# Half of a weight transfer moved ahead on SP's queue in a fused decoder layer: packed down weights asked for after attention's last transposes

## The chip, the cores and the metric

The kernel runs on all 8 cores of one Trainium2 chip. The batch of 16 is cut into 8 pairs, each core computes the whole layer for its 2 batch entries, and no core reads what another wrote. The time of a run is device microseconds of the slowest core. Differences of about 0.3% (1.35 us here) are what a measurement of this kernel can tell from no change.

## What is computed

One post-norm decoder layer for x of 16 x 256 x 512:

```
x = layernorm(x + attn(x))      # gated attention, 16 heads: L2-normed q, k, v; squared ReLU scores;
                                #   out = tanh_norm(aggregate) * tanh(silu(gate)) * exp(ls_hws);  out @ Wo
x = layernorm(x + gamma * xattn(x, ctx))   # keys = values = ctx, 4 units a core of 128 x 512; softmax over 512 columns
x = layernorm(x + rms(ffn(x)))  # w_gu, w_down stored as 4-bit digits with scales per group of 128:
                                #   h = silu(x w_gate) * (x w_up);  y = h w_down;  y / rms(y)
```

The feed-forward weights come packed: `down_packed` holds eight 4-bit digits in each 32-bit word, `down_scales` one half-precision factor for each of 11 groups and 512 outputs. The kernel takes the digits out on VectorE, multiplies them by the scales, and splits the products into a high and a low half-precision part.

## The kernel before

Three phases share one instruction stream on each engine: gated attention in 8 steps, cross-attention over 4 units of 16 slots, and the feed-forward over 22 tiles. The order is written out by hand: the cross-attention's slots 0 to 23 are placed in the gaps of attention's tail (`TAIL_TENSOR`, `TAIL_VECTOR`, `TAIL_GPSIMD`), later slots follow one another, and the steps of taking the weights apart stand in slots of their own (`DECODE_SLOTS`). Every engine runs its own list in order and waits on semaphores.

All transfers of the kernel are issued by SyncE (SP), one after the other, on one queue (q1 of the page). In the stretch that matters SP's list is: gate and up weights (`load_gate_up`, L1114), the stacks of units 0 and 1 (`stack_x`, L1368, 12 transfers of 32 KB a unit), two rows of maxima of unit 0 (`maxima_row`, L1381, 2 KB each), a wait until attention's last residual is added (`s_z`), then `load_down`: two transfers of 352 KB for the packed down weights (L1119, 64 partitions each) and one of 1408 KB for the down scales (L1121, the same 11 KB written to all 128 partitions); after it the first maxima row of unit 1, the stack of unit 2 (into the tile `r_gate`), the second row of unit 1, the stack of unit 3, and the rest.

A maxima row is the negated row maximum of a pair of heads. VectorE finds it (L1626), PE transposes it (L1412), ScalarE rounds it (`m16`, L1535, tile `c_m`), and SP copies it as a 97th row below the stacked x parts. The second score product of cross-attention, `scores_T` (L1424), reads that row; for heads of unit u, pair p it waits for `s_mrow`. A unit's first score product, `scores` (L1403), reads its stack and waits for the stack's transfers. In PE's order slot 29 begins unit 1's `scores_T`, and slot 32 begins unit 2's `scores` on `r_gate`; `weigh` (L1441 to L1447) multiplies the weights by the values.

The packed down weights land in the region `r_out`. Until then it holds attention's aggregate and its gated output in two parts, which `transpose_o` (L435) reads on PE; the semaphore `s_tro` counts those transposes, 2 for each of 8 steps. The scales land in `r_wo`, which attention's last output projection (L450) reads until `s_z` counts up. VectorE first reads the packed words in slot 38 (L1175 on `r_out`), and the scales in slot 46 (L1195 on `r_wo`).

Of the kernel before, what the change touches and what calls it, by code (L numbers as in the profile page):

```python
# [85 lines left out]
def attention_phase(nc, mem, xs, ident, ident16, x, w_qg, w_kv, w_o, ls_iaw, ls_hws, fw):  # L86
# [11 lines left out]
    TT = T // P  # L98
# [14 lines left out]
    def sem(name):  # L113
        return mem.sem("a_" + name)
# [82 lines left out]
    s_silu = sem("silu_done")  # L197
# [8 lines left out]
    s_tqk = sem("qk_transposed")  # L206
# [6 lines left out]
    s_ags = sem("aggregate_squares")  # L213
# [11 lines left out]
    s_tro = sem("output_transposed")  # L225
    s_oT = sem("oT_ready")
# [17 lines left out]
    S = len(ORDER)  # L244
# [796 lines left out]

    phase = Phase(sync, tensor, scalar, gpsimd, vector)
    phase.S, phase.TT, phase.z_all = S, TT, TT * RESIDUALS[S]
    phase.s_tqk, phase.s_silu, phase.s_ags, phase.s_oT = s_tqk, s_silu, s_ags, s_oT
    phase.s_z, phase.s_x1, phase.s_wlo, phase.stages = s_z, s_x1, s_wlo, len(ALL_STAGES)
    return phase

# [1 line left out]
class FfnWeights:  # L1049
# [67 lines left out]
    def load_down(self, sp):  # L1117
        for half in range(2):
            sp.dma_start(self.dn_pk[half * P // 2:(half + 1) * P // 2], self.down_packed.rearrange("j b c -> b j c")  # L1119
                         ).then_inc(self.s_dpk, 16)  # L1120
        sp.dma_start(self.dn_scale, self.down_scales.rearrange("(a j) o -> a j o", a=1).broadcast_to([P, self.J, self.D])  # L1121
                     ).then_inc(self.s_dsc, 16)

# [1017 lines left out]
def decoder_layer(nc, x, ctx, w_qg, w_kv, w_o, ls_iaw, ls_hws, gamma, gate_up_packed, gate_up_scales, down_packed,  # L2141
                  down_scales, out):
    B, T, D = x.shape
    TT = T // P
    UNITS = B * TT

    with ExitStack() as stack:
        mem = Memory(nc, stack)
        xs = mem.sb("xs", [P, B, TT, D])
        ident, ident16 = mem.sb("ident", [P, P]), mem.sb("ident16", [P, P], F16)  # L2150
        fw = FfnWeights(nc, mem, ident16, gate_up_packed, gate_up_scales, down_packed, down_scales)
        attention = attention_phase(nc, mem, xs, ident, ident16, x, w_qg, w_kv, w_o, ls_iaw, ls_hws, fw)
        cross = cross_phase(nc, mem, xs, ident, fw, attention, ctx.rearrange("b (u p) d -> (b u) p d", p=P), gamma)
        ffn = ffn_phase(nc, mem, xs, ident, fw, cross, out.rearrange("b t d -> (b t) d"))
        block = stack.enter_context(nc.Block())
        S = attention.S
# [29 lines left out]
        @block.sync  # L2186
        def _(sp):
            load_gamma, load_ctx, stack_ctx, stack_x, maxima_row = cross.sync(sp)
            asides = [lambda: (load_ctx(0), load_ctx(1)), load_gamma, lambda: stack_ctx(0),
                      lambda: (load_ctx(2), stack_ctx(1)), lambda: load_ctx(3), lambda: stack_ctx(2), lambda: stack_ctx(3)]  # L2190
            attention.sync(sp, asides)

            sp.wait_ge(attention.s_wlo, attention.stages)
            fw.load_gate_up(sp)
            stack_x(0)
            stack_x(1)
            maxima_row(0, 0)
            maxima_row(0, 1)
            sp.wait_ge(attention.s_z, attention.z_all)
            fw.load_down(sp)  # L2200
            maxima_row(1, 0)
            stack_x(2)
            maxima_row(1, 1)
            stack_x(3)
            for u in range(2, UNITS):
                maxima_row(u, 0)
                maxima_row(u, 1)
            ffn.sync(sp)
# [120 lines left out]
```

## Time and profile before

| | |
|---|---|
| median of 3 runs | 449.88 us (448.82, 449.88, 450.06) |
| profiled execution, its own time | 451.37 us |
| span of its slowest core (core 4) | 449.6 us |
| spans of cores 0 to 7 | 444.2, 444.2, 448.5, 444.2, 449.6, 444.2, 444.6, 448.7 us |
| busy on core 4 | PE 401.1, VectorE 361.7, ScalarE 280.9, GpSimd 232.5 us |
| transfers of core 4 | 27.18 MB, mean 60 GB/s |

A span is the time from a core's first to its last instruction; the profiled execution's own time is 1.8 us above the longest span. The page, the waits, the chain and the timelines are those of core 4 unless another core is named; times in them are microseconds from that core's own first instruction. PE's rows overlap: a matmul's row is longer than the distance to the next one, since matmuls are pipelined. A row of the timeline may stand for several instructions ("x2"): it then spans from the first one's start to the last one's end.

### The profile page before, as it was taken

To read this page: it belongs to the slowest core of one execution; us is meant where nothing else is said; L and a number is where in the kernel's file an instruction comes from. 1 tells how busy PE (TensorE), PEld (TensorE's weight loads), DVE (VectorE), ACT (ScalarE), POOL (GpSimd) and SP (SyncE) were. 2 spreads that over 40 slices of the span, in tenths; PEclk is the share of its full clock that TensorE was granted. 3 is DMA by queue.
4 is the path that set the end of the run, shared out by engine and by line. 5 is a ranking of instruction groups with operands and counts; after the bars stand their busy time and mean duration, and the time that the engine had idled before them with its cause. 6 is when DMAs were issued, how large, how long until landed. Compare 5 with 4: busy or idle time off the path is not lost.

```text
span 449.6 us, 7210 instructions; the slowest of 8 cores (444.2 to 449.6 us)
## 1 busy us (share of the span) xinstructions
PE 401.1 (89%) x2388; PEld 216.5 (48%) x2388; DVE 361.7 (80%) x740; ACT 280.9 (62%) x609; POOL 232.5 (52%) x265
## 2 busy tenths in 40 slices
PE   1999999999899799999996789699988999999782
PEld 1354654545455355564564333143434547656440
DVE  1589799888988877776889978579999687878994
ACT  2585987584695573747354157367768797757651
POOL 9435353444443434444535045435756996657762
PEclk9999999999999999999999999699999999999998
DMA  8960432542506313105001007100000000000001
GB/s 201 305 164 1 99 103 58 153 117 72 148 17 165 82 47 75 34 0 126 5 0 49 23 0 172 59 24 12 2 0 1 1 0 1 3 0 1 24 26 47
DMA packets 15665, 27.18 MB, mean 60 GB/s; under 512 B 2824, under 2 KB 7304, under 8 KB 15500
## 3 DMA queue, kind: packets, MB, share of 16 engines
q1 hardware_dynamic: 15628, 26.72, 22.2%
q8 instruction: 19, 0.31, 0.3%
q14 instruction: 18, 0.15, 0.1%
HBM read 22.50 MB, written 1.05 MB: 52 GB/s over the span
## 4 chain that ended last, share of the span: by engine, by line
PE 46%; DVE 29%; ACT 10%; issue 6%; POOL 5%; DMA 3%; POOLq 0%; SPq 0%; ACTq 0%; DVEq 0%
PE bank L367 13%; PE bank L450 6%; PE bank L342 4%; PE bank L1447 4%; PE bank L415 3%; DVE r_w L770 3%; PE bank L1828 3%; PE bank L1403 2%; DVE c_mx L1626 2%; PE bank L1424 2%; DMA xs<-in_x 2%; POOL a_rno L717 2%; PE bank L1841 2%; DVE r_wo L770 2%; ACT r_wo L1883 2%
## 5 line engine op out<-in xcount | busy, mean ns | idle before, releaser
L367 PE MATMUL bank<-r_w,r_x_parts 128*128 128x512 f16 x504 | 115.9, 379 | 2.3 <-DVE r_w L770 2.3
L717 POOL TENSOR_TENSOR a_rno<-a_ssq,a_neg_half 128x8 f32<-128x8 f32 (+1 forms) x32 | 48.1, 1504 | 66.7 <-DVE a_ssq L796 66.4
L367 PEld LDWEIGHTS bank<-r_w,r_x_parts 128*128 128x128 f16 x504 | 47.4, 98 | 54.8 <-DVE r_w L770 3.3
L1596 POOL TENSOR_TENSOR r_v<-r_scores,r_v 128x512 f16<-128x512 f32 x32 | 39.2, 1230 | 50.3 <-ACT r_scores L1523 50.0
L1626 DVE TENSOR_REDUCE c_mx<-bank 128x1 f32<-128x512 f32 x64 | 43.0, 683 | 12.3 <-PE bank L1403 12.0
L1828 PE MATMUL bank<-r_ctx,r_w 128*128 128x256 f16 x352 | 45.7, 272 | 6.5 <-DVE r_wo L2012 4.9
L450 PE MATMUL bank<-r_wo,r_out_t 128*128 128x512 f16 x192 | 43.8, 379 | 1.5 <-DVE r_out_t L787 1.4
L1523 ACT ACTIVATE r_scores<-bank 128x512 f32<-128x512 f32 x64 | 37.9, 598 | 10.3 <-PE bank L1424 10.1
L1828 PEld LDWEIGHTS bank<-r_ctx,r_w 128*128 128x128 f16 x352 | 32.6, 98 | 23.4 <-issue 11.4
L770 DVE SCALAR_TENSOR_TENSOR r_w<-r_stage,r_w 128x256 f16<-128x256 f32 (+1 forms) x56 | 31.4, 616 | 8.8 <-ACT r_w L553 8.6
L724 POOL TENSOR_TENSOR a_ari<-a_ass,a_neg_half 128x4 f32<-128x4 f32 x16 | 19.4, 1215 | 29.6 <-DVE a_ass L823 29.6
L1447 PE MATMUL bank<-r_scores,c_vT 128*128 128x512 f32 x64 | 33.4, 602 | 0.0
L415 PE MATMUL bank<-r_v,r_scores 128*128 128x128 f32 x256 | 31.8, 277 | 0.4 <-ACT r_scores L592 0.4
L732 POOL TENSOR_TENSOR r_gate<-r_gate,a_acc 128x512 f32<-128x512 f32 x16 | 17.9, 1118 | 26.0 <-DVE a_acc L836 26.0
L553 ACT ACTIVATE r_w<-r_stage 128x256 f16<-128x256 f32 (+1 forms) x56 | 25.9, 540 | 8.6 <-DMA r_stage<-in_w_qg 5.2
L415 PEld LDWEIGHTS bank<-r_v,r_scores 128*128 128x128 f32 x256 | 30.3, 192 | 1.9 <-ACT r_scores L592 0.8
L450 PEld LDWEIGHTS bank<-r_wo,r_out_t 128*128 128x128 f16 x192 | 18.4, 97 | 24.1 <-DVE r_out_t L787 2.7
L564 ACT ACTIVATE r_raw<-bank 128x512 f32<-128x512 f32 x30 | 18.4, 613 | 18.5 <-DVE r_qk L815 13.8
L1522 ACT ACTIVATE r_v<-bank 128x512 f16<-128x512 f32 x32 | 19.1, 596 | 17.1 <-PE bank L1424 17.1
L793 DVE TENSOR_REDUCE a_ssq<-r_squares 128x8 f32<-128x512 f32 (+1 forms) x32 | 21.8, 680 | 6.5 <-ACT r_squares L572 6.4
L2012 DVE SCALAR_TENSOR_TENSOR r_wo<-bank,gu_scale,r_wo 128x256 f32<-128x256 f32 x44 | 19.7, 477 | 6.5 <-ACT r_wo L1883 6.0
L2012 DVE SCALAR_TENSOR_TENSOR r_stage<-bank,gu_scale,r_stage 128x256 f32<-128x256 f32 x43 | 19.4, 478 | 6.6 <-ACT r_stage L1883 6.0
(179 smaller groups left out, 865.1 us busy)
## 6 DMA issues: line engine op xcount, KB each, us to landing
r_stage<-in_w_qg SPq DMA_DIRECT2D x14, 384.0 KB, 4.9
r_stage<-in_w_kv SPq DMA_DIRECT2D x14, 384.0 KB, 5.3
r_stage<-in_w_o SPq DMA_DIRECT2D x16, 256.0 KB, 2.8
r_stacks<-r_ctx SPq DMA_DIRECT2D x48, 32.0 KB, 1.9
r_stage<-in_gate_up_packed SPq DMA_DIRECT2D x2, 704.0 KB, 8.7
r_wo<-in_down_scales SPq DMA_DIRECT2D x1, 1408.0 KB, 14.1
xs<-in_x SPq DMA_DIRECT2D x2, 512.0 KB, 11.5
r_ctx<-in_ctx SPq DMA_DIRECT2D x4, 256.0 KB, 5.8
```

The source lines that it names most:

```text
L367: ins = nc.tensor.matmul(pp[t][:], xT[a][:, kt, b * T + t * P:b * T + (t + 1) * P], w[k % 2][:, c, kt, kind * 512:(kind + 1) * 512], start ...
L415: ins = nc.tensor.matmul(value_bank(a, pair)[:, it, e, :], att[:, pair, e, jt * T + it * P:jt * T + (it + 1) * P], v_n[:, a % 2, jt, h * D ...
L450: ins = nc.tensor.matmul(y[t][:], oT[:, op, h, t * P:(t + 1) * P], wo[k % 2][:, wp, h, :], start=(begins and h == 0 and n == 0), stop=(END ...
L553: ins = nc.scalar.activation(dst[HI], src, ACT.Copy, scale=WS)
L717: nc.gpsimd.tensor_tensor(r, ssq[:, j, 0:heads], neg_half[:, 0:heads], ALU.pow).then_inc(s_pow, 1)
L770: ins = nc.vector.scalar_tensor_tensor(out=dst[LO], in0=src, scalar=WS, in1=dst[HI], op0=ALU.mult, op1=ALU.subtract)
L1447: ins = nc.tensor.matmul(bank[:], vT[:, u, lt - LTS, h, :], wgt[:, h % 2, lt, :], start=first, stop=last)
L1523: nc.scalar.activation(wgt[:, h % 2, lt, :], scoreT[j % 2][:], ACT.Exp, scale=SCALE).then_inc(s_exp, 1)
L1596: nc.gpsimd.tensor_tensor(w_lo[:, n % W_RING, :], wgt[:, h % 2, lt, :], w_hi[:, n % W_RING, :], ALU.subtract).then_inc(s_wlo, 1)
L1626: nc.vector.tensor_reduce(mx[:, u % 2, j:j + 1], score[j % 2][:], AXX, ALU.max, negate=True).then_inc(s_mx, 1)
L1828: ins = nc.tensor.matmul(bank[:, e * TB:(e + 1) * TB], fw.w_gu[:, h, g, j * P:(j + 1) * P], xT[:, c, g, b * TB:(b + 1) * TB], start=(c == ...
L2012: nc.vector.scalar_tensor_tensor(out=half, in0=z_bank(m)[:, TB:2 * TB], scalar=fw.gu_scale[:, h, n % J, g:g + 1], in1=half, op0=ALU.mult, ...
```

## The change

The load of the down weights is cut in two. The packed weights are now asked for right after the first maxima row of unit 0, behind a wait for all 16 of attention's output transposes. The scales keep the place that the whole load had, behind `s_z` and ahead of unit 1's first row. The second maxima row of unit 0 now stands behind the packed weights. No transfer is added or changed in size, and no compute engine's list changes.

```
--- before.py
+++ after.py
@@ -1041,7 +1041,7 @@
 
     phase = Phase(sync, tensor, scalar, gpsimd, vector)
     phase.S, phase.TT, phase.z_all = S, TT, TT * RESIDUALS[S]
-    phase.s_tqk, phase.s_silu, phase.s_ags, phase.s_oT = s_tqk, s_silu, s_ags, s_oT
+    phase.s_tqk, phase.s_silu, phase.s_ags, phase.s_oT, phase.s_tro = s_tqk, s_silu, s_ags, s_oT, s_tro
     phase.s_z, phase.s_x1, phase.s_wlo, phase.stages = s_z, s_x1, s_wlo, len(ALL_STAGES)
     return phase
 
@@ -1118,6 +1118,8 @@
         for half in range(2):
             sp.dma_start(self.dn_pk[half * P // 2:(half + 1) * P // 2], self.down_packed.rearrange("j b c -> b j c")
                          ).then_inc(self.s_dpk, 16)
+
+    def load_down_scales(self, sp):
         sp.dma_start(self.dn_scale, self.down_scales.rearrange("(a j) o -> a j o", a=1).broadcast_to([P, self.J, self.D])
                      ).then_inc(self.s_dsc, 16)
 
@@ -2195,9 +2197,11 @@
             stack_x(0)
             stack_x(1)
             maxima_row(0, 0)
+            sp.wait_ge(attention.s_tro, TT * S)
+            fw.load_down(sp)
             maxima_row(0, 1)
             sp.wait_ge(attention.s_z, attention.z_all)
-            fw.load_down(sp)
+            fw.load_down_scales(sp)
             maxima_row(1, 0)
             stack_x(2)
             maxima_row(1, 1)
```

## Rows read from the trace of the kernel before

**Rows 1.** Spans of the cores, us from first to last instruction, and mean granted TensorE clock.

```profile
core 1: 444.2 us, clock 0.992
...
core 2: 448.5 us, clock 0.987
...
core 4: 449.6 us, clock 0.988
...
core 5: 444.2 us, clock 0.994
...
core 7: 448.7 us, clock 0.987
```

**Rows 2.** Waits of core 4, 250:350: waiter, releaser, total us, times, longest us.

```profile
PE bank L1424 <- DMA r_qk<-c_m: 3.4, 1, 3.4
```

**Rows 3.** Timeline of PE, core 4: start, us, line, operation, tiles, count, [idle before, releaser].

```profile
281.61 0.39 PE L1403 MATMUL bank<-r_stacks,r_qk 96*128 96x512 f16 x1
...
285.39 0.61 PE L1424 MATMUL bank<-r_qk,r_stacks 97*128 97x512 f16 x1 [3.39 <-DMA r_qk<-c_m]
...
292.02 0.38 PE L1403 MATMUL bank<-r_stacks,r_gate 96*128 96x512 f16 x1
```

**Rows 4.** Stretch 285.3:292 of core 4: PE, PEld, DVE, ACT, POOL busy, PEclk, DMA share, GB/s.

```profile
285.30:292.00 6.70, 6.61 (x13) 1.87 (x14) 2.31 (x4) 2.77 (x5) 2.31 (x2) 0.51 0.12 32
```

**Rows 5.** Timeline of SP's transfers, core 4, 250:312.

```profile
256.35 13.27 SPq L1381 DMA_DIRECT2D r_raw<-c_m  x2
...
269.67 1.40 SPq L1119 DMA_DIRECT2D r_out<-in_down_packed  x2
...
271.11 0.64 SPq L1121 DMA_DIRECT2D r_wo<-in_down_scales  x1
...
279.58 0.71 SPq L1381 DMA_DIRECT2D r_qk<-c_m  x1
```

**Rows 6.** Tile in_down_packed, core 4: us from issue to landing of its two transfers.

```profile
DMA to landing us min/median/max: 4.8/8.1/11.4
```

**Rows 7.** Tile in_down_scales, core 4: us from issue to landing of its one transfer.

```profile
DMA to landing us min/median/max: 14.1/14.1/14.1
```

**Rows 8.** Timeline of PE, core 5, the same place.

```profile
283.01 0.39 PE L1424 MATMUL bank<-r_qk,r_stacks 97*128 97x512 f16 x1 [1.53 <-DMA r_qk<-c_m]
...
286.68 0.38 PE L1403 MATMUL bank<-r_stacks,r_gate 96*128 96x512 f16 x1
```

**Rows 9.** Timeline of PE, core 2, the same place.

```profile
285.72 0.39 PE L1424 MATMUL bank<-r_qk,r_stacks 97*128 97x512 f16 x1 [2.96 <-DMA r_qk<-c_m]
```

**Rows 10.** Timeline of SP's transfers, core 1: the row of unit 1's first pair.

```profile
280.06 0.71 SPq L1381 DMA_DIRECT2D r_qk<-c_m  x1
```

**Rows 11.** Timeline of PE, core 1, the same place.

```profile
282.41 0.38 PE L1424 MATMUL bank<-r_qk,r_stacks 97*128 97x512 f16 x1
...
286.41 0.38 PE L1403 MATMUL bank<-r_stacks,r_gate 96*128 96x512 f16 x1
```

**Rows 12.** Timeline of PE, core 0, the first product on unit 2's stack.

```profile
286.70 0.38 PE L1403 MATMUL bank<-r_stacks,r_gate 96*128 96x512 f16 x1 [0.45 <-DMA r_gate<-r_ctx]
```

**Rows 13.** Timeline of SP's transfers, core 7: the row of unit 1's first pair.

```profile
280.43 0.71 SPq L1381 DMA_DIRECT2D r_qk<-c_m  x1
```

**Rows 14.** Timeline of PE, core 4: the last transposes of attention's output.

```profile
254.33 0.62 PE L435 MATMUL bank<-ident,r_out 128*128 128x128 f16 x8 [0.57 <-DVE r_out_t L787]
```

**Rows 15.** Stretch 257:269 of core 4, columns as in rows 4.

```profile
257.00:269.00 12.00, 10.34 (x46) 4.30 (x45) 9.02 (x20) 6.09 (x12) 4.24 (x5) 1.00 0.00 0
```

**Rows 16.** Timeline of DVE, core 4: first use of the packed weights and of the scales.

```profile
302.71 0.61 DVE L1175 TENSOR_SCALAR r_w<-r_out,to_low 128x512 uint16<-128x512 uint16 x2
...
313.17 1.77 DVE L1195 SCALAR_TENSOR_TENSOR r_stage<-r_w,r_wo 128x1024 f32<-128x1024 f16 x1
```

**Rows 17.** Tile in_gate_up_packed, core 4: us from issue to landing of its two transfers.

```profile
DMA to landing us min/median/max: 7.5/8.7/9.8
```

**Rows 18.** Tile in_down_scales, core 6: us from issue to landing.

```profile
DMA to landing us min/median/max: 11.4/11.4/11.4
```

More of the change, by code:

```diff
@@ L1043, in attention_phase @@
     phase.S, phase.TT, phase.z_all = S, TT, TT * RESIDUALS[S]
-    phase.s_tqk, phase.s_silu, phase.s_ags, phase.s_oT = s_tqk, s_silu, s_ags, s_oT
+    phase.s_tqk, phase.s_silu, phase.s_ags, phase.s_oT, phase.s_tro = s_tqk, s_silu, s_ags, s_oT, s_tro
     phase.s_z, phase.s_x1, phase.s_wlo, phase.stages = s_z, s_x1, s_wlo, len(ALL_STAGES)
@@ L1120, in load_down, with load_down_scales @@
                          ).then_inc(self.s_dpk, 16)
+    def load_down_scales(self, sp):
         sp.dma_start(self.dn_scale, self.down_scales.rearrange("(a j) o -> a j o", a=1).broadcast_to([P, self.J, self.D])
@@ L2197, in _ @@
             maxima_row(0, 0)
+            sp.wait_ge(attention.s_tro, TT * S)
+            fw.load_down(sp)
             maxima_row(0, 1)
             sp.wait_ge(attention.s_z, attention.z_all)
-            fw.load_down(sp)
+            fw.load_down_scales(sp)
             maxima_row(1, 0)
```

## The prediction

> **What bounds the kernel now.** I read the cores' spans first, because the time is that of the slowest core [rows 1]. They don't scatter, they fall in two groups: cores 1 and 5 end at 444.2 us, cores 2, 4 and 7 at 448.5 to 449.6, with a lower mean clock. So in this execution the slowest core lost about 5 us that others running the same list did not lose. The waits of the slowest core name a candidate: PE waits once, 3.4 us, for a transfer into `r_qk` out of `c_m`, that is a maxima row [rows 2]. PE's timeline puts it in place: unit 1's first `scores_T` (L1424) starts at 285.39 after 3.39 us of idleness, so PE stood ready at 282.00 [rows 3]. From there to the first product on unit 2's stack at 292.02 are 6.63 us, and the granted clock of that stretch is 0.51, so almost all of it ran at 1.2 GHz and not at 2.4 [rows 3, 4]. PE had done nothing for 3.4 us when the clock fell.
>
> Why the row is late stands in SP's list [rows 5]. It was issued at 279.58, when ScalarE had rounded the maxima, on the queue in which the down weights had been asked for at 269.67 and the scales at 271.11. The packed halves landed up to 11.4 us after their issue, thus not before about 281 [rows 6], the scales at 271.11 + 14.1 = 285.2 [rows 7], and 0.2 us later PE went on. The row is held by the big transfers in front of it.
>
> The other cores show what the same place costs without that. On core 5 PE waits 1.53 us there, and the same instructions, L1424 to the first on `r_gate`, take 286.68 - 283.01 = 3.67 us, at full clock [rows 8]. Core 2 waits 2.96 us [rows 9] and ends among the slow ones. On core 1 the row is issued at 280.06 and read at 282.41 [rows 10, 11]: no more than 2.35 us after its issue. From the first product on `r_gate` to the end are 449.6 - 292.02 = 157.6 us on core 4, 444.2 - 286.68 = 157.5 on core 5 and 444.2 - 286.41 = 157.8 on core 1 [rows 1, 3, 8, 11]. What is lost or won ahead of that product reaches the end in full.
>
> **The change, part by part.** *The new wait.* SP comes to it after unit 0's first row, issued at 256.35. That row needs maxima which PE transposes behind attention's last output transposes, and these began at 254.33 and took 0.62 us [rows 5, 14]. The wait is met when SP arrives: 0. If it weren't, the second row of unit 0 would stand behind it, and nothing else that is urgent.
>
> *The packed halves, moved.* They take 1.40 us of SP, now from about 257.06 to 258.46. Behind them stands only unit 0's second row, issued at 256.35 + 13.27 - 0.65 = about 268.97 in any case, because SP waits there for ScalarE [rows 5]. So 10 us of SP's idleness hide the issue: 0. The queue is empty in that stretch: DMA share 0.00 from 257 to 269 [rows 15]. The slowest half took 11.4 us beside the scales [rows 6]; even so it is down at about 269.1, when the row comes. Without cover the row would wait as unit 1's does now, which is a rival below. An earlier landing gives nothing itself: VectorE first reads the packed words at 302.71, some 21 us after they land now [rows 16].
>
> *The scales, left in place.* SP reaches them 1.4 us earlier, at 269.67, and nothing is in front of them. No row shows this transfer alone. From above: as slow as on core 4 now, 14.1 us, which puts them down at 283.8 [rows 7]; the shortest seen behind the packed halves is 11.4 us, which gives 281.1 [rows 18]. From below I take the nearest like transfer: the gate and up weights, as many bytes in two pieces, land 7.5 and 9.8 us after their issues [rows 17]. With issues half of SP's 1.40 us apart that is 10.5 us at the most for all, landing by 280.2. I take 10 us, which is 279.7: this transfer is the nearest in size and has no other big one in front of it. They are read at 313.17 [rows 16], so their own date matters to nobody; only what they hold back does.
>
> The Trainium skill, page "DMA: Bandwidth & Descriptors", section "Anatomy of one DMA — SWDGE (gpsimd) path", fits a transfer as 2.0 us plus its bytes over 436 GB/s. By that the scales' 1.44 MB would be an estimate of 5.3 us, landing at 275.0, though the fit is for GpSimd's path and no run here shows such a speed; the rows' 10 us decide, and by either the row is clear.
>
> *The row of unit 1.* It is still issued at 279.58. If the scales are down it lands within core 1's 2.35 us, at 281.93, and PE is ready at 282.00. On core 4 this saves the 3.39 us of waiting, and with it the fall of the clock, 6.63 - 3.67 = 2.96 us.
>
> *What is late next.* The stack of unit 2, issued behind the row. On core 0, where the row was in time, PE waits 0.45 us for it [rows 12]. I take 0.45 as given back at worst and 0 at best.
>
> **The sum.** Core 4: 3.39 + 2.96 - 0.45 = 5.9 us, to 443.7. But the time is that of the slowest core, and then this is another one. Core 7 issues the row latest of those shown, at 280.43 [rows 13]. From the row's issue to the first product on `r_gate` is 6.35 us on core 1, 6.80 with the wait for the stack. So core 7 gets there at 286.8 to 287.2 and ends 157.6 us later, at 444.4 to 444.8. The slowest span falls from 449.6 to about 444.6, by 5.0 us. The profiled execution's own time is 451.37, 1.8 above its span, and would become 446.4. The median shown is 1.5 us below that execution; taking the 5.0 us off it gives 444.9, but its slowest core may have lost less than this one's. I take the middle, 445.6, with 444.3 to 447.0 as this case's own range.
>
> **The rivals.** *The scales alone still hold the row.* The Trainium skill says on the same page, section "Queues, rings and completion order", that each engine takes its descriptors in ring order and that a transfer's semaphore is raised only after every earlier write from that engine. By that rule it is of no matter which big transfer was moved, only when the last one in front of the row ends. Core 4's row, released 0.2 us behind the scales, agrees. Here it would mean: at 11.4 to 14.1 us the scales end at 281.1 to 283.8, against 282.00 when PE is ready, a wait of 0 to 1.8 us on some core. Core 5 paid 1.53 us and kept its clock; so this costs up to 1.8 us more than the forecast, 447.4. For it: no core shows this transfer faster than 11.4 us. Against it: each of those shared the queue with the packed halves. [...]
>
> *The change does not do what it says.* The row may be late for a reason of its own, for instance that a transfer of 2 KB out of eight partitions is slow in itself, and fall beside the scales' landing by accident. Then cores keep waiting 3 us and the time stays at 449.9. Against it: core 1's row took 2.35 us at the most.
>
> *Slower: unit 0's second row is held by the packed halves.* It is now behind 704 KB on the one queue. If these take more than 14 us (landing after 271, 2 us behind the row's issue), PE waits in slot 21 as it does now in slot 29: at core 4's price 3.39 + 2.96 = 6.3 us, against 5.0 won, so 451.2. For it: the slowest half needed 11.4 us. Against it: that was with twice as many bytes of scales beside it, and now nothing is.
>
> **How the numbers follow.** Forecast 0.72 (445.6), scales hold the row 0.15 (447.4), nothing changes 0.08 (449.9), slower 0.05 (451.2). A measurement of this kernel tells 0.3% or 1.35 us from no change, so faster is below 448.5: all of the forecast and most of the second case, 0.83; within the bound 0.12; slower 0.05. The range runs from 443.9, a little below the median less 5.0 us, up to 449.0, where the second case has lost most of its gain.
>
> **What would show it.** Right: the packed halves issued near 257 and landed before 269; the scales issued near 269.7 and landed near 279.7; PE's wait ahead of unit 1's first L1424 under 0.5 us on all cores; no fall of the clock between 282 and 292; all eight spans within 444 to 445. Wrong: a wait of 1 us or more for `r_qk<-c_m`, a new wait in slot 21 for `r_raw<-c_m`, or spans still in two groups though that wait is gone, which would mean that what parts the cores lies elsewhere.

## The result: the wait is gone on every core, and the time falls by 0.7%

The changed kernel takes 446.38 us (median of six runs, 445.83 to 446.58), the kernel before, run beside it, 449.88 (median of five, 448.55 to 451.12). The ratio is 0.9933, with a 95% interval of 0.9906 to 0.996: faster, by 3.5 us between the medians and by 3.0 us after the ratio. Medians and ratios in this document leave out executions of 462 us and more, in which cores of a die ran at a lower granted clock (0.94 or less where it is on record), among them all the first runs of four experiments. The profiled execution of the changed kernel took 446.58 us, 1.8 above its longest span, as the one of before.

The spans of the changed kernel first (core, us from the first to the last instruction, mean granted clock). They answer to [rows 1]:

```profile
core 0: 443.8 us, clock 0.995
core 1: 444.8 us, clock 0.992
...
core 4: 443.2 us, clock 0.994
...
core 7: 444.6 us, clock 0.992
```

Core 4 was the slowest and has lost 6.4 us; core 1, which had not waited for its row, now sets the end. All eight lie between 443.2 and 444.8 us.

Core 1 is the one to read, since it ends last. SP's transfers on it (start, us, line, operation, tiles, count), answering to [rows 5, 10]:

```profile
257.46 0.71 SPq L1383 DMA_DIRECT2D r_raw<-c_m  x1
258.22 1.39 SPq L1119 DMA_DIRECT2D r_out<-in_down_packed  x2
270.08 0.69 SPq L1383 DMA_DIRECT2D r_raw<-c_m  x1
270.82 0.55 SPq L1123 DMA_DIRECT2D r_wo<-in_down_scales  x1
...
280.69 0.69 SPq L1383 DMA_DIRECT2D r_qk<-c_m  x1
```

The landing of the packed halves on the changed kernel's core 1, then of the scales on the same core (us from issue to landing), answering to [rows 6, 7]:

```profile
DMA to landing us min/median/max: 5.4/5.7/6.0
```

```profile
DMA to landing us min/median/max: 6.6/6.6/6.6
```

The packed halves are down near 265, 5 us before the next row is issued. The scales are down at 270.82 + 6.6 = 277.4, 3.3 us before unit 1's row is issued at 280.69. Over all cores the halves need 3.9 to 6.0 us and the scales 6.2 to 7.1.

PE's timeline of the changed kernel's core 1 (start, us, line, operation, tiles, count, idle before in brackets), answering to [rows 3, 11]; the change moves line 1424 to 1426 and 1403 to 1405:

```profile
282.72 0.39 PE L1405 MATMUL bank<-r_stacks,r_qk 96*128 96x512 f16 x1
283.03 0.38 PE L1426 MATMUL bank<-r_qk,r_stacks 97*128 97x512 f16 x1
...
287.24 0.38 PE L1405 MATMUL bank<-r_stacks,r_gate 96*128 96x512 f16 x1 [0.26 <-DMA r_gate<-r_ctx]
```

The row is read 283.03 - 280.69 = 2.34 us after its issue, and no idle time stands in front of it. In the lists of PE's waits no core has an entry for `r_qk<-c_m` any more. What is left in this place is the wait for unit 2's stack: 0.21 to 0.27 us on cores 0, 1, 2, 3 and 5, none on the others.

Three stretches of core 1, and one of core 0 (stretch, us, busy time of PE, PEld, DVE, ACT and POOL, granted clock, DMA share, GB/s); the first two answer to [rows 15, 4]:

```profile
257.00:269.00 12.00, 10.24 (x47) 4.13 (x45) 9.61 (x21) 5.96 (x11) 3.69 (x4) 1.00 0.28 60
285.30:292.00 6.70, 6.41 (x23) 2.46 (x23) 6.70 (x12) 5.34 (x12) 2.74 (x3) 1.00 0.14 36
242.00:246.00 4.00, 3.24 (x9) 1.28 (x10) 2.63 (x9) 0.41 (x2) 2.18 (x2) 0.64 0.15 39
```

```profile
242.00:246.00 4.00, 3.21 (x21) 1.62 (x22) 3.46 (x11) 0.41 (x2) 2.03 (x3) 1.00 0.17 41
```

Where the queue had been empty it now moves 60 GB/s, and PE's work there (10.24 us) is what it was on core 4 before (10.34). From 285.3 to 292 the granted clock is 1.00, thus 2.4 GHz, where core 4 had 0.51. Core 1 loses its clock in another place, from 242 to 246. PE's timeline there, core 1 and then core 0 of the changed kernel:

```profile
242.76 3.69 PE L450 MATMUL bank<-r_wo,r_out_t 128*128 128x512 f16 x9 [0.79 <-DVE r_out_t L787]
```

```profile
243.36 2.12 PE L450 MATMUL bank<-r_wo,r_out_t 128*128 128x512 f16 x9 [0.79 <-DVE r_out_t L787]
```

The same nine matmuls take 1.57 us more. Cores 1, 3 and 7, with a clock of 0.992, have this fall and end at 444.3 to 444.8; the other five have none there and end at 443.2 to 443.8. Before the change cores 0, 1, 2 and 7 had it too, below the larger loss.

### The profile page after: what moved, and what is told of

It reads as the page before. It is cut to its first block, busy times and chain, and to the rows that moved or that the text cites. A ratio compares the mean times of both kernels' runs of the same rounds, so it can differ in the third digit from the quotient of the medians.

```text
span 444.8 us, 7210 instructions; the slowest of 8 cores (443.2 to 444.8 us)
## 1 busy us (share of the span) xinstructions
PE 399.6 (90%) x2388; PEld 216.4 (49%) x2388; DVE 361.5 (81%) x740; ACT 280.5 (63%) x609; POOL 232.4 (52%) x265
## 4 chain that ended last, share of the span: by engine, by line
PE 45%; DVE 29%; ACT 10%; POOL 6%; issue 6%; DMA 2%; POOLq 0%; SPq 0%; ACTq 0%; DVEq 0%
PE bank L367 13%; PE bank L450 7%; PE bank L342 4%; PE bank L1449 3%; PE bank L415 3%; DVE r_w L770 3%; PE bank L1830 3%; DVE c_mx L1628 2%; PE bank L1405 2%; DMA xs<-in_x 2%; POOL a_rno L717 2%; PE bank L1426 2%; PE bank L1843 2%; DVE r_wo L770 2%; ACT r_wo L1885 2%
## 5 line engine op out<-in xcount | busy, mean ns | idle before, releaser
L450 PE MATMUL bank<-r_wo,r_out_t 128*128 128x512 f16 x192 | 45.3, 389 | 1.5 <-DVE r_out_t L787 1.4
L564 ACT ACTIVATE r_raw<-bank 128x512 f32<-128x512 f32 x30 | 18.4, 613 | 20.0 <-DVE r_qk L815 13.8
L1524 ACT ACTIVATE r_v<-bank 128x512 f16<-128x512 f32 x32 | 19.1, 596 | 12.4 <-PE bank L1426 12.3
```

The lines of the kernel that those rows point to most:

```text
L450: ins = nc.tensor.matmul(y[t][:], oT[:, op, h, t * P:(t + 1) * P], wo[k % 2][:, wp, h, :], start=(begins and h == 0 and n == 0), stop=(END ...
```

## The experiments

The theory: unit 1's row is late because it stands behind packed halves and scales on one queue, and the slowest core pays twice, for the wait and for the fall of PE's clock behind it. The rivals: the gain comes from the early date of the packed words themselves; or the scales alone would do the harm; or the fall of the clock has nothing to do with the wait.

The first four kernels were run twice, so each stands with two expectations, that of the first run ahead; the times are those of the second. PE's waits for the row in the first runs' traces agree with what follows: none with the scales moved behind; 1.0 to 1.5 us on four cores with 704 KB put back; none with 352 KB; 0.9 and 1.6 us on two cores with PE kept busy.

### The scales moved instead of the packed words

Kernel before, with the packed halves in their old place and the scales behind unit 1's second row.

```diff
+    def load_down_scales(self, sp):
         sp.dma_start(self.dn_scale, ...
...
             maxima_row(1, 1)
+            fw.load_down_scales(sp)
             stack_x(3)
```

> The packed weights stay where they were before the change (asked for near 269.7, in one place ahead of unit 1's first maxima row); the scales alone move, behind unit 1's second row. Theory (what counts is how much is still to be moved in front of the row when it is issued): the packed halves alone are down some 5 us after their issue, near 275, so the row finds a free queue, PE waits under 0.5 us ahead of unit 1's first scores_T, the clock does not fall there, and the time is that of the changed kernel, 446.4 (445.8 to 446.9). The scales land near 300, ahead of their first use. Rival 1 (the packed weights' own early date is what helps): nothing won, 449.9 with waits of 3 us on some cores. Rival 2 (the row is slow of itself): the same 449.9.

> The packed weights stay where they were before the change (ahead of unit 1's first maxima row, behind unit 0's rows); the scales alone move, behind unit 1's second row. Theory (what counts is how much is still to be moved in front of the row when it is issued): the packed halves alone are down some 5 us after their issue, the row finds a free queue, PE waits under 0.5 us ahead of unit 1's first scores_T on all cores, no fall of the clock there, and the time is that of the changed kernel, 446.4 (445.8 to 446.9). Rival (the packed weights' own early date is what helps): nothing won, 449 to 450.

Measured: 446.7 us (446.42 to 446.84) against 449.46, ratio 0.9925 (0.9902 to 0.9948). No core waits for the row. SP's transfers on core 0 of this kernel, and PE's timeline there:

```profile
269.14 1.40 SPq L1119 DMA_DIRECT2D r_out<-in_down_packed  x2
...
280.62 0.69 SPq L1383 DMA_DIRECT2D r_qk<-c_m  x1
...
292.50 0.44 SPq L1123 DMA_DIRECT2D r_wo<-in_down_scales  x1
```

```profile
282.96 0.38 PE L1426 MATMUL bank<-r_qk,r_stacks 97*128 97x512 f16 x1
...
287.01 0.38 PE L1405 MATMUL bank<-r_stacks,r_gate 96*128 96x512 f16 x1
```

The packed halves go out at 269.14, as before the change, and the row is still read 2.34 us after its issue. So the early date of the packed words is not the gain. Either of the two loads may stay in front of the row; both together may not.

### The packed bytes put back in front of the scales

Changed kernel, with both packed halves loaded a second time, into a tile that nobody uses, ahead of the scales.

```diff
             sp.wait_ge(attention.s_z, attention.z_all)
+            fw.load_spare(sp)
             fw.load_down_scales(sp)
             maxima_row(1, 0)
...
             stack_x(3)
+            sp.wait_ge(fw.s_spare, 32)
```

> The changed kernel, and at the old place, ahead of the scales, the same two packed transfers once more, into a spare tile that nobody reads: 704 KB. The weights are still there early, the queue in front of the row is as full as before the change. Theory (bytes in front of the row): the scales land 12 to 14 us after their issue, PE waits 1.5 to 3.5 us on the cores, the clock falls on those that wait about 3 us, and the time is back at 449 to 451. Rival (the early date of the packed weights is the gain): 446.4 as the changed kernel.

> The changed kernel, and at the old place, ahead of the scales, the same two packed transfers once more, into a spare tile that nobody reads: 704 KB. The weights are still there early, the queue in front of the row is as full as before the change. Theory (bytes in front of the row): the scales land 11 to 14 us after their issue instead of 6.2 to 7.1, PE waits 1.3 to 3.5 us on several cores, the clock falls only on those that wait about 3 us, and the time goes up to between 447.5 and 450.5, according to whether one core waits that long. Rival (the early date of the packed weights is the gain): 446.4 as the changed kernel, without a wait.

Measured: 449.41 us (446.9 to 452.65) against 449.46, ratio 0.9994 (0.9961 to 1.0027): the gain is gone. The scales land 9.9 to 13.8 us after their issue. Core 7, the slowest of this kernel: two of the spans, SP's transfers, the landing of its scales, PE's timeline and the stretch behind the wait.

```profile
core 1: 443.9 us, clock 0.993
...
core 7: 447.8 us, clock 0.990
```

```profile
269.78 1.28 SPq L1126 DMA_DIRECT2D spare<-in_down_packed  x2
271.10 0.62 SPq L1130 DMA_DIRECT2D r_wo<-in_down_scales  x1
...
279.64 0.70 SPq L1390 DMA_DIRECT2D r_qk<-c_m  x1
```

```profile
DMA to landing us min/median/max: 13.8/13.8/13.8
```

```profile
285.08 0.61 PE L1433 MATMUL bank<-r_qk,r_stacks 97*128 97x512 f16 x1 [3.02 <-DMA r_qk<-c_m]
...
290.29 0.38 PE L1412 MATMUL bank<-r_stacks,r_gate 96*128 96x512 f16 x1
```

```profile
285.00:288.40 3.40, 3.32 (x8) 0.82 (x8) 0.74 (x2) 1.09 (x2) 1.15 (x1) 0.50 0.19 52
```

This is core 4 of before again, with bytes that nobody reads. The scales land at 271.10 + 13.8 = 284.9, and 0.2 us later PE goes on, after 3.02 us of idleness and at a granted clock of 0.50. From there to the first product on `r_gate` it takes 5.21 us, where core 5 of before took 3.67 [rows 8]. The core pays 3.02 + 1.54 = 4.56 us. Cores 1, 3 and 6 wait 1.4, 0.5 and 0.6 us and keep their clock, four wait for nothing, and these seven end at 442.3 to 445.1. Core 4 is one of the four, though its scales land 12.7 us after their issue, later than core 1's (12.2): the landing alone doesn't say which core waits; the part on the rivals below shows what does. One core in eight is enough, since the time is that of the slowest.

### Half of those bytes put back

The same edit with one half, 352 KB.

```diff
-        for half in range(2):
+        for half in range(1):
...
-            sp.wait_ge(fw.s_spare, 32)
+            sp.wait_ge(fw.s_spare, 16)
```

> The changed kernel with one half of the packed weights, 352 KB, loaded once more into a spare tile ahead of the scales: half the dose of the run beside it. Theory (bytes in front of the row, and 2 to 3 us of slack in the changed kernel between the scales' landing at about 276 to 277 and the row's issue near 279.6): the scales land near 279, the row is clear or late by under 0.5 us, time 446.3 to 447.0. Rival (any second big transfer in front of the row brings the old wait back, whatever its size): 449 to 450.

> The changed kernel with one half of the packed weights, 352 KB, loaded once more into a spare tile ahead of the scales: half the dose of the run with 704 KB, which put the waits of 0.5 to 3.0 us back on four of eight cores. Theory (bytes in front of the row): the scales land 8 to 11.5 us after their issue, near 279 to 281, waits of 0 to 0.5 us ahead of unit 1's first scores_T, no fall of the clock there, time 446.3 to 447.2. Rival (any second big transfer in front of the row brings the old wait back, whatever its size): 449 to 450.

Measured: 446.4 us (446.05 to 447.12, four executions) against 449.28, ratio 0.9934 (0.9892 to 0.9975). Core 1 waits longest; its scales (SP's transfer and its landing), PE's timeline and the stretch around the wait:

```profile
271.49 0.62 SPq L1130 DMA_DIRECT2D r_wo<-in_down_scales  x1
```

```profile
DMA to landing us min/median/max: 12.4/12.4/12.4
```

```profile
284.10 0.39 PE L1433 MATMUL bank<-r_qk,r_stacks 97*128 97x512 f16 x1 [0.98 <-DMA r_qk<-c_m]
```

```profile
280.00:290.00 10.00, 9.02 (x31) 3.21 (x30) 10.00 (x16) 7.37 (x16) 6.80 (x6) 1.00 0.23 75
```

Again PE goes on 0.2 us after the scales' landing (271.49 + 12.4 = 283.9). But a wait of 0.98 us leaves the clock at 1.00, and the time doesn't move. The landing spreads from 7.6 to 12.4 us over the cores, more than I had expected (up to 11.5), and on no core but core 1 does PE wait for the row. With 704 KB in front of the scales there is harm, with 352 KB there was none.

### PE kept busy while it waits

Kernel before, with eight matmuls on data already at hand ahead of unit 1's first `scores_T`; their result is overwritten. The row stays late.

```diff
+            if (u, j) == (1, 0):
+                for _ in range(BUSY):
+                    nc.tensor.matmul(tr[:], stk_c[0:KS, 0, 0, 0:P], stk_x[0][0:KS, 0, :], start=True, stop=True)
```

> The kernel before the change, with 8 extra matmuls of 0.22 us (1.75 us together, their results unused) ahead of unit 1's first scores_T, where PE waits for the late row. The transfers are untouched. Theory (of the 6.3 us that the slowest core loses, 3.4 are the wait and 2.96 the half clock that follows it): the row still lands 3 us after PE could use it, but PE's idleness shrinks to about 1.6 us as on core 5, the clock stays up from 282 to 292 on all cores, the slow cores end at 446 to 446.8 and the others 1.5 us later than before, at 445.7 to 446; time 447.8 to 448.6. Rival (the clock's fall costs nothing of its own, or follows something else than the idle PE): slow cores still at 448.5 to 449.6, time 449.9 to 451.

> The kernel before the change, with 8 extra matmuls of 0.22 us (1.75 us together, their results unused) ahead of unit 1's first scores_T, where PE waits for the late row. The transfers are untouched. Theory (of the 6.3 us that the slowest core loses, 3.4 are the wait and 2.96 the half clock that follows it): the row lands as late as before, PE's idleness shrinks from 3.0 to 3.4 us to under 1.8, the clock stays up from 282 to 292 on all cores, the slow cores end at 446 to 446.8, the others 1.5 us later than before, at 445.7 to 446; time 447.8 to 448.6. Rival (the clock's fall costs nothing of its own, or follows something else than the idle PE): slow cores still at 448.5 to 449.6, time 449.9 to 451.

Measured: 447.87 us (447.74 to 449.22) against 449.46, ratio 0.9961 (0.9943 to 0.9978). Core 7, the slowest of this kernel: span, PE's timeline, and the stretch.

```profile
core 7: 446.1 us, clock 0.996
```

```profile
282.04 1.89 PE L1420 MATMUL bank<-r_raw,r_stacks 96*128 96x512 f16 x8
284.87 0.39 PE L1428 MATMUL bank<-r_qk,r_stacks 97*128 97x512 f16 x1 [0.94 <-DMA r_qk<-c_m]
...
288.54 0.38 PE L1404 MATMUL bank<-r_stacks,r_gate 96*128 96x512 f16 x1
```

```profile
282.00:292.00 10.00, 9.06 (x36) 3.33 (x34) 8.62 (x14) 5.71 (x11) 3.87 (x4) 1.00 0.16 44
```

The row still comes 2.83 us late (284.87 - 282.04), but the engine was idle for only 0.94 of it, and the stretch behind runs at 1.00: 3.67 us to the first product on `r_gate`, the number of [rows 8]. No core loses its clock between 282 and 292. This shows the second term by itself: with the row as late as before, 1.6 us come back (449.46 to 447.87). The 1.5 us that are left to the changed kernel's 446.38 are what the late row and the extra matmuls' own time cost together, which this run doesn't part.

### What parts the cores now: a fill in attention's tail

The changed kernel's slowest cores still lose 1.57 us near 243. Unused matmuls, 5, 3 and 3, were put where PE idles 1.2, 0.8 and 0.8 us in front of that place.

```diff
             gap(0)
+            fill(5)
             transpose_o(u, 0, True, None)
             gap(1)
+            fill(3)
             transpose_o(u, 1, True, None)
             gap(2)
+            fill(3)
             project_out(u, gap)
```

> The changed kernel with 5, 3 and 3 extra matmuls of 0.22 us (results unused) in the three stretches of 1.17, 0.79 and 0.79 us in which PE waits between attention's last products, near 239, 241 and 242. In the changed kernel the cores still fall in two groups: 443.2 to 443.8 with a mean clock of 0.994 to 0.995, and 444.3 to 444.8 with 0.992, whose clock falls near 243 for about 3.4 us, right behind these stretches. Theory (the idle PE lets the clock fall and this sets the slowest core now): no core's clock falls there, all spans 443.0 to 443.9, time 445.2 to 445.8, about 0.8 us better than the changed kernel. Rival (the fall is hidden or follows something else): 446.2 to 446.6. Slower if the extra matmuls hold up the transposes behind them: 446.7 to 447.3.

Measured: 446.35 us (445.78 to 447.15), ratio 0.992 (0.99 to 0.9939). That is the changed kernel's time: a miss. Core 1 of this kernel, three stretches, and PE's timeline at the start of the third:

```profile
242.00:246.00 4.00, 3.86 (x18) 1.48 (x16) 3.47 (x12) 0.41 (x2) 2.18 (x2) 1.00 0.16 43
263.50:266.50 3.00, 1.35 (x6) 0.30 (x4) 2.96 (x11) 1.41 (x3) 0.57 (x1) 1.00 0.00 0
266.50:270.00 3.50, 3.49 (x8) 1.32 (x9) 1.82 (x3) 1.32 (x4) 2.40 (x3) 0.52 0.00 0
```

```profile
266.51 0.51 PE L1412 MATMUL bank<-r_stacks,r_qk 96*128 96x512 f16 x1 [1.11 <-DVE c_mx L1635]
```

The fall near 243 is gone on every core, as meant. But on five of the eight the clock now falls between 264.7 and 267.5, where PE does 1.35 us of work in 3.0 and then waits 1.11 us for VectorE's maxima. The loss came at the next thin stretch instead. It can come there without the fills too: in the second profile of the changed kernel, below, core 5 has a granted clock of 0.62 from 266.5 to 270.

### Both thin stretches filled

The last kernel with two more fills in cross-attention, around slots 17 and 18; beside it the changed kernel was run again on the same chip.

```diff
+                if SLOTS * s + i == 18:
+                    fill(5)
                 if has(s):
                     scores(s, i)
...
+                if SLOTS * s + i == 17:
+                    fill(2)
```

> The kernel with fillers in attention's tail (5, 3 and 3 extra matmuls near 239 to 242, results unused), which removed the fall of the clock near 242 on all cores and had it come at 265 to 267 on five of eight instead, at the next thin stretch of PE; here 2 and 5 more such matmuls of 0.22 us stand in that stretch, in its idle times of 0.7 and 1.3 us ahead of the first weigh and of unit 1's third scores. Theory (the clock falls at whatever stretch PE leaves thinnest, and each fall costs the core that has it 1.0 to 1.5 us): no fall before the end of the kernel on any core, all spans 442.5 to 443.9, time 445.0 to 445.7, 0.7 to 1.3 us below the changed kernel beside it. Rival (the fall moves on to a third place, or the fillers cost what they bring): 446.2 to 446.8, as the changed kernel.

> The changed kernel itself on the same chip as the runs beside it, as their yardstick: 446.4 (445.8 to 446.9), the row of unit 1 without a wait, cores in two groups 1 us apart by whether their clock fell near 243.

Measured: 445.3 us (445.04 to 445.87), ratio to before 0.9918 (0.9889 to 0.9946). The changed kernel beside it: 446.5 us (446.13 to 446.74), ratio 0.9939 (0.9915 to 0.9964). The two ranges don't meet (five and six executions): 1.2 us less than the changed kernel, though this is a little under the 1.35 us that a measurement of this kernel tells from no change. What was expected of the changed kernel's cores failed: in its second profile only core 3 loses its clock near 243 (it ends at 444.8 us), core 5 loses it near 267 (444.8), and core 1 ends at 444.3 without either. Core 2, the slowest of the filled kernel, in the two later stretches; and its span beside the fastest:

```profile
263.50:266.50 3.00, 2.88 (x14) 1.01 (x12) 2.66 (x7) 1.71 (x4) 0.88 (x1) 1.00 0.00 0
266.50:270.00 3.50, 3.48 (x14) 1.19 (x12) 2.73 (x7) 1.82 (x4) 2.61 (x3) 1.00 0.00 0
```

```profile
core 2: 444.1 us, clock 0.995
...
core 4: 441.6 us, clock 0.994
```

No core loses its clock before 435.9 us, close to the end. The cores still end 2.5 us apart; what parts them then stays open. The fills of cross-attention were not run without those of the tail.

## Why the prediction was right, step by step

**The bound.** Right. The wait and the slow clock behind it were what the slowest core lost. The packed bytes in front of the scales bring both back (3.02 and 1.54 us on core 7), and PE kept busy takes the second away alone.

**The moved halves and the new wait cost nothing.** Right: PE has no wait for `r_raw<-c_m` on any core. The halves land 3.9 to 6.0 us after their issue. The rival on the slower side needed more than 14 us and was never near.

**The scales alone.** The term was mis-sized: 10 us were taken, 6.2 to 7.1 were measured. The nearest like transfer, the gate and up weights [rows 17], was too slow a model. The estimate of 5.3 us from the Trainium skill, page "DMA: Bandwidth & Descriptors", section "Anatomy of one DMA — SWDGE (gpsimd) path", lies nearer and is still too low by 0.9 to 1.8 us. The sum didn't suffer: what was wanted was only that the scales be down when the row is issued. They are, with 3.3 us to spare on core 1 where 10 us would have left nothing (270.82 + 10 = 280.8 against 280.69).

**The row.** Right: 2.35 us were taken from issue to read, 2.34 and 2.35 measured on cores 1 and 4.

**The next thing late.** Right: the stack of unit 2, 0 to 0.45 us taken, 0 to 0.27 measured.

**The spans.** Core 4 was to reach 443.7 and reached 443.2. Core 7 was to become the slowest, at 444.4 to 444.8; it reached 444.6, and core 1 stands beside it at 444.8, for the fall near 243, which the prediction didn't name. That the forecast slowest core is again among the slow ones is in part luck: the fall near 243 came on cores 0, 1, 2 and 7 before, on 1, 3 and 7 after, on core 3 alone in the second profile. The sign that all spans lie within 444 to 445 failed by 0.8 us on the lower side. The cores still lie in two groups, 1.1 us apart on the average, with the wait gone: one of the prediction's own signs of being wrong, and it means what was said there, that what parts the cores now lies elsewhere.

**From span to time.** The step that failed is "I take the middle". One route was the new span plus the 1.8 us around it, 446.4; the other took the full 5.0 us off the median, 444.9. The first was right, to 0.1 us. The second assumed that the median execution's slowest core loses what the profiled one's lost, and the text had named that doubt. The kernel before scatters from run to run (446.85 to 453.29 us), the changed one by less than 1 us (445.83 to 446.74). So what is taken away with the wait is a varying loss: 4.8 us of span in the profiled executions (449.6 to 444.8), 3.5 at the median. That the scatter is the unluckiest core's wait fits this, but only profiled executions show waits. The middle of the two routes lay 0.8 us too low.

**The rivals.** Scales alone holding the row: no wait anywhere; what failed first was the rival's landing time. The rule that the prediction cites for it from the Trainium skill, page "DMA: Bandwidth & Descriptors", section "Queues, rings and completion order", that a semaphore is raised only after every earlier write from the same DMA engine, agrees with the traces in the three places shown with a late row, [rows 3, 7] and the two with bytes put back: PE went on 0.2 us after the scales' landing. But the prediction's conclusion, that only the end of the last transfer in front of the row matters, is too strong. Core 1 of before, whose row [rows 10, 11] show, speaks against it; here is its transfer of the scales and their landing:

```profile
271.60 0.62 SPq L1121 DMA_DIRECT2D r_wo<-in_down_scales  x1
```

```profile
DMA to landing us min/median/max: 12.0/12.0/12.0
```

These scales landed at 271.60 + 12.0 = 283.6, and PE had read the row at 282.41, 1.2 us earlier. The trace's records of single pieces of a transfer say why. The row goes out as eight pieces of 256 bytes, the scales as 128 pieces of 11 KB. On core 1 the row's eight pieces were through at 281.59, while pieces of the scales went on until 283.21. On core 4 seven pieces were through at 282.22 and the eighth at 284.62, right behind a piece of the scales that ended at 284.60. On core 7 the eighth came at 285.10, behind one that ended at 285.08. So the row is as late as the slowest of its pieces, and a late end of the scales does harm only where it stands in front of one of them. This is how core 4 with 704 KB put back could wait for nothing: the eight pieces of its row were through at 280.97, its scales' pieces only at 283.29.

"Nothing changes" fell with the wait. The upper end of the range, 449.0, takes the slow clock into the case of 0 to 1.8 us of waiting as well; no run shows that price there, and the 1.53 us on core 5 of before left the clock at full speed [rows 8].

## What to carry to other kernels

Where a small urgent transfer shares a queue with large ones, write down when the last large one lands and not only when the small one is issued: in the traces here PE went on no more than 0.2 us after that where the small one held it, and on some cores more than 1 us before. Move as many bytes out of the way as make the last one land in time (here either load would do, and 352 KB more in front cost nothing). On eight cores, look at what only the slowest core loses, and expect the median to gain another amount than the profiled execution if that loss varies from run to run. Here a forecast for the profile's span plus what lay around it came to 446.4, a difference taken off the median to 444.9, and 446.38 was measured.

## What was not expected of the hardware

- Alone in the queue the scales' 1.44 MB land after 6.2 to 7.1 us on all cores (6.6 to 8.2 in the kernel with both fills). Behind 352 KB it is 7.6 to 12.4, behind 704 KB 9.9 to 13.8: the spread between cores, 0.9 to 1.6 us alone, becomes 4 to 5 us. What makes one core's transfer slow and another's not is open.
- One of its eight pieces held a row of 2 KB for the last 2.4 us (core 4 of before: seven through at 282.22, the last at 284.62).
- A wait of 1 us left the granted clock at 1.00 (0.98 us on core 1 with 352 KB); 3.02 and 3.39 us of idleness were followed by 0.50 and 0.51.
- With PE kept busy in one thin stretch the fall near 243 came 22 to 25 us later, on five cores of eight, and nothing was won; with both stretches filled it was 1.2 us of 446.5.
